# Self-attention with a stack's four heads side by side in the scores, and the maximum as a spare row of the queries

## The edit

- KS is laid out by key tile, with the four heads of a stack side by side in each. In the first attention a score unit is one query tile against one key tile with 4 heads (512 columns), 10 a stack and no longer 16 of 128 to 512 columns. The causal mask is added by a matmul on the diagonal units only, and VectorE takes one plain minimum per head (tensor_reduce), joined over key tiles by a small one. The last attention keeps its units and its fused add and minimum.
- One spare role row of each head holds -1 in the keys and the row's minimum in the queries (QM). QM is made in ps_m: the stack's query rows again, and the minima turned and added to them by matmuls. The matmuls with minus and MT go.
- KS is written by full copies of 128 partitions, with a scale of 1 or 0 and a bias that writes the -1. The clearing of KS and minus on GpSimd goes; its other memsets wait until the normalisation is done. ScalarE makes all copies but two of stack 0, which VectorE makes.
- In the first attention the rotation's partners come from column-swapped weights and not from a swap matmul. Stacks 2 and 3 are built between the first minima's scores. Masks and stack matrices are copied before the normalised input is kept. The biases of the values and of the output are one matmul each.

```diff
+    NC = NT if rope else NT // 2
+    HR = ROLES * dh
+    SHIFT = SHIFT_ROW
+    UNITS = [(t, c) for t in reversed(range(NT)) for c in range(t + 1)] if rope else [(t, g) for t in range(nq) for g in range(STACK)]
+    EACH = len(UNITS)
...
-        QS, KS = st.sb("QS", [P, NSTACK, NQ], F32R), st.sb("KS", [P, NSTACK, STACK, S], F32R)
+        QS, KS = st.sb("QS", [P, NSTACK, NQ], F32R), st.sb("KS", [P, NSTACK, NT, STACK, P], F32R)
+        QM = st.sb("QM", [P, 2, NQ], F32R)
...
+        causal, causalT = (st.sb(n, [P, P], F32R) for n in ("causalr", "causalTr")) if rope else (None, None)
+        junk = None if rope else st.sb("junk", [P, NJUNK, S])
+        least = st.sb("least", [P, 2, NT, NT, STACK]) if rope else None
...
+            if i == 1 and j == 0:
+                for part, src in enumerate((high, low_part)):
+                    ins = pe.matmul(ps_m[:], spread[:, j, i, part, :], src[:, i, 0:n], start=(part == 0), stop=(part == 1))
+                ins.then_inc(stack_copied, 1)
...
             engine.wait_ge(stacked_a, j + 1)
-            engine.wait_ge(stacked_v, j + 1)
+            engine.wait_ge(stacked_v, 1)
+        def by_head(bank):
+            return bank.rearrange("p (c k) -> p c k", c=NT)
...
-                pool.memset(KS[:, 0].bitcast(F32), 0.0).then_inc(k_cleared, 1)
-                pool.memset(low[:], 0.0).then_inc(cleared, 1)
-                pool.memset(minus[:].bitcast(F32), 0.0).then_inc(cleared, 1)
-                pool.memset(VA[:], 0.0).then_inc(cleared, 1)
...
-                for j in range(1, NSTACK):
-                    pool.memset(KS[:, j].bitcast(F32), 0.0).then_inc(k_cleared, 1)
-                pool.wait_ge(k_cleared, NSTACK)
-                if not rope:
+                if rope:
+                    pool.wait_ge(norm.xn_ready, NT)
+                else:
+                    pool.wait_ge(own_ready, 1)
                     gauss = st.piece("gauss").rearrange("p (t s) -> p t s", t=nq)
                     for t in range(nq):
                         pool.tensor_scalar(addend[:, t, :], gauss[:, t, :], st.piece("lam"), -1.0, ALU.mult, ALU.mult).then_inc(addend_ready, 1)
+                    pool.wait_ge(addend_ready, nq)
+                pool.memset(low[:], 0.0).then_inc(cleared, 1)
+                if rope:
+                    pool.wait_ge(cleared, 1)
+                    pool.wait_ge(raw_kept, 1)
+                    pool.tensor_tensor(QT[:], raw[:], st.piece("cos"), ALU.mult).then_inc(cosined, 1)
+                    pool.wait_ge(cosined, 1)
+                pool.memset(VA[:], 0.0).then_inc(cleared, 1)
...
+                if rope:
+                    for n, (name, sem) in enumerate((("wk", k_made), ("wk_swapped", k_made), ("wq", q_made), ("wq_swapped", q_made))):
+                        pe.matmul(ps_p[:, n, :], st.piece(name), norm.xnT[:], start=True, stop=True).then_inc(sem, 1)
+                else:
+                    pe.matmul(ps_p[:, 0, :], st.piece("wk"), norm.xnT[:], start=True, stop=True).then_inc(k_made, 1)
+                    pe.wait_ge(own_ready, 1)
+                    pe.matmul(ps_p[:, 2, 0:NQ], st.piece("wq"), own_q[:], start=True, stop=True).then_inc(q_made, 1)
+                if rows["bv"]:
+                    pe.matmul(ps_o[:].rearrange("p (t d) -> p t d", t=NT), core.ones[:, :],
+                              core.row(rows["bv"]).unsqueeze(1).to_broadcast([1, NT, D]), start=True, stop=False)
...
-                if rope:
-                    for i in (1, 0):
-                        pe.wait_ge(qkv_kept, 2 - i)
-                        pe.matmul(ps_p[:, i, :], st.piece("swap"), raw[:, i, :], start=True, stop=True).then_inc(swapped, 1)
...
+                for i in (1, 0):
+                    for _ in range(WARM_OPEN[1 - i]):
+                        pe.matmul(ps_s[:, 0, :], ident, st.w[:, 0:S], start=True, stop=True)
+                    stack(pe, i, 0)
+                for i in (1, 0):
+                    stack(pe, i, 1)
...
+                    bank, mine = ps_s[:, u % NM, :], QS[:, j, t * P:(t + 1) * P]
+                    if not rope:
+                        ins = pe.matmul(by_head(bank), mine, KS[:, j, :, x, :], start=True, stop=True)
+                    elif x < t:
+                        ins = pe.matmul(bank, mine, KS[:, j, x].rearrange("p g k -> p (g k)"), start=True, stop=True)
+                    else:
+                        if u < EACH:
+                            pe.wait_ge(masks_kept, 2)
+                        pe.matmul(bank, mine, KS[:, j, x].rearrange("p g k -> p (g k)"), start=True, stop=False)
+                        ins = pe.matmul(by_head(bank), identr[:], causal[:].unsqueeze(1).to_broadcast([P, STACK, P]), start=False, stop=True)
+                    ins.then_inc(scored, 1)
...
-                def turn_low(j):
-                    pe.wait_ge(shifted, (j + 1) * EACH)
+                def shift_queries(j):
...
+                    for part, src in enumerate((high, low_part)):
+                        pe.matmul(ps_m[:, 0:NQ], spread[:, j, 0, part, :], src[:, 0, 0:NQ], start=(part == 0), stop=False)
+                    pe.wait_ge(shifted, (j + 1) * EACH)
+                    if rope:
+                        pe.wait_ge(lowered, (j + 1) * (NT - 1))
                     for t in range(nq):
-                        ins = pe.transpose(ps_m[:, t * P:(t + 1) * P], low[:, j % 2, t, :], ident)
+                        ins = pe.matmul(ps_m[:, t * P:(t + 1) * P], low[:, j % 2, t, :], ident, start=False, stop=(t == nq - 1))
...
-                        pe.wait_ge(masks_kept, 1)
+                        pe.wait_ge(masks_kept, 3 if rope else 1)
...
-                            pe.matmul(bank, KS[:, j, g, k * P:(k + 1) * P], QS[:, j, q0:q0 + nn], start=True, stop=False)
-                        for bank, g in zip(banks, (2 * pair, 2 * pair + 1)):
-                            pe.matmul(bank, minus[:, g, :], MT[:, j % 2, q0:q0 + nn], start=False, stop=False)
+                            pe.matmul(bank, KS[:, j, k, g, :], QM[:, j % 2, q0:q0 + nn], start=True, stop=False)
...
+                scores_until(3)
+                for i in (1, 0):
+                    stack(pe, i, 2)
+                scores_until(5)
+                for i in (1, 0):
+                    stack(pe, i, 3)
                 scores_until(EACH + LEAD)
-                turn_low(0)
+                shift_queries(0)
...
+                act.activation(identr[:], ident, ACT.Copy).then_inc(masks_kept, 1)
+                st.arrive(act)
+                if rope:
+                    act.activation(causal[:], st.piece("causal"), ACT.Copy).then_inc(masks_kept, 1)
+                    act.activation(causalT[:], st.piece("causalT"), ACT.Copy).then_inc(masks_kept, 1)
+                    act.wait_ge(core.stack_loaded, 16)
+                act.activation(spread[:].rearrange("p j i a n -> p (j i a n)"), st.piece("stack"), ACT.Copy).then_inc(stack_kept, 1)
...
-                    keep_matrices()
+                    act.wait_ge(q_made, 1)
+                    act.activation(raw[:], ps_p[:, 2, :], ACT.Copy).then_inc(raw_kept, 1)
+                else:
+                    act.wait_ge(k_made, 1)
+                    act.activation(KT[:], ps_p[:, 0, :], ACT.Identity, bias=st.piece("bk")).then_inc(k_ready, 1)
+                    act.wait_ge(q_made, 1)
+                    act.activation(QT[:], ps_p[:, 2, 0:NQ], ACT.Identity, bias=st.piece("bq")).then_inc(q_ready, 1)
...
+                def keep_stack(j, heads):
+                    act.wait_ge(stack_made, 2 * j + 1)
+                    for g in heads:
+                        act.activation(KS[:, j, :, g, :], by_head(bank_stack(1, j)), ACT.Identity,
+                                       bias=core.const("shift_row")[:, g:g + 1], scale=core.const("stack_of")[:, g:g + 1])
+                    act.wait_ge(stack_made, 2 * j + 2)
+                    act.activation(QS[:, j, :], bank_stack(0, j), ACT.Copy).then_inc(stacked_a, 1)
+                keep_stack(0, (0, 1))
+                for j in range(1, NSTACK):
+                    keep_stack(j, range(STACK))
+                    if j == 1 and not rope:
+                        act.wait_ge(addT_ready, 1)
+                        act.activation(addT_high[:], addT[:], ACT.Copy).then_inc(addT_kept, 1)
...
-                    own_tiles(dve, chain, core)
...
-                    cosine(1)
+                    dve.wait_ge(k_made, 1)
+                    chain.done(dve.tensor_tensor(KT[:], ps_p[:, 0, :], st.piece("cos"), ALU.mult))
                     sine(1)
-                    cosine(0)
-                    keep_low(dve, 1)
+                    dve.wait_ge(cosined, 1)
                     sine(0)
-                    keep_low(dve, 0)
-                else:
-                    keep_low(dve, 1)
-                    keep_low(dve, 0)
...
+                keep_low(dve, 1)
+                keep_low(dve, 0)
+                dve.wait_ge(stack_copied, 1)
+                for g in (2, 3):
```

(67 more changed lines are left out.)

118 lines of the change are left out of this document (24 added, 94 removed).

## What the kernel has to compute

```python
def _L0_attn_ref(x, Wq, Wk, Wv, Wo):          # 16 heads of 8
    q, k, v = (proj(Wq), proj(Wk), proj(Wv))
    q = _apply_rope(q, cos, sin)              # pairs (even, odd) turned by an angle
    k = _apply_rope(k, cos, sin)
    scores = jnp.einsum('bhqd,bhkd->bhqk', q, k) * scale
    scores = jnp.where(causal[None, None], scores, -jnp.inf)
    attn = jax.nn.softmax(scores, axis=-1)
    out = jnp.einsum('bhqk,bhkd->bhqd', attn, v)
    return jnp.einsum('bsd,ed->bse', out, Wo)
...
def _L3_attn_ref(x, Wq, bq, Wk, bk, Wv, bv, Wo, bo, prior_lambda):   # 16 heads of 8
    scores = jnp.einsum('bhqd,bhkd->bhqk', Q, K) / math.sqrt(hd)
    scores = scores + prior_lambda * _gaussian_mask(Lx)[None, None, :, :]
    attn = jax.nn.softmax(scores, axis=-1)
    out = jnp.einsum('bhqk,bhkd->bhqd', attn, V)
    return out @ Wo.T + bo
...
x = x + _L0_attn_ref(_layernorm(x), ...)      # sublayer 0
...
x = x + _L3_attn_ref(_layernorm(x), ...)      # sublayer 9
```

## Baseline

| | |
|---|---|
| time, median of 3 runs | 1145.87 us (1136.85 to 1150.13) |
| profiled execution, its time / span of the slowest core | 1140.69 / 1138.9 us |
| spans of the 8 cores | 1109.3 to 1138.9 us |
| busy: PE, DVE, ACT, POOL | 964.1 (85%), 702.4 (62%), 415.8 (37%), 346.3 us (30%) |
| first attention | about 9.5 to 117 us of the span |
| last attention | about 982 to 1073 us |
| 34 to 48 us (minima of stack 0): PE, DVE busy; granted clock | 9.60, 11.56 of 14 us; 0.65 |
| 62 to 96 us: PE, DVE busy; granted clock | 30.23, 15.91 of 34 us; 1.00 |
| 1011 to 1022 us (minima of stack 0): PE, DVE busy; granted clock | 8.63, 8.82 of 11 us; 0.53 |
| 1022 to 1054 us: PE, DVE busy; granted clock | 31.02, 13.44 of 32 us; 1.00 |
| L1097 DVE TENSOR_REDUCE mx<-ps_s, 128x616, in another stage | 0.80 us each |

### Its profile

How to read it: one execution, slowest core, us unless ns; L and a number is a source line. 1 busy time by engine, 2 the same in 40 slices (tenths; PEclk the granted TensorE clock), 3 DMA queues, 4 the chain that set the end, 5 groups by cost and what they waited for, 6 DMA issues and landing times. The chain is left out here.

```text
span 1138.9 us, 16990 instructions; the slowest of 8 cores (1109.3 to 1138.9 us)
## 1 busy us (share of the span) xinstructions
PE 964.1 (85%) x5422; PEld 751.3 (66%) x5422; DVE 702.4 (62%) x2653; ACT 415.8 (37%) x984; POOL 346.3 (30%) x599
## 2 busy tenths in 40 slices
PE   5788889879989887797787969899998889789887
PEld 2466667556869765466566757777776768558667
DVE  4642545456622259999999999996562521554154
ACT  2334224223234345453443434333331344323324
POOL 4000222213021114545455455544362021410123
PEclk9799879989989999997898979767559879869978
DMA  4000300203020000000000000000003020000110
GB/s 114 1 1 1 111 21 1 75 14 135 1 106 2 10 1 1 1 1 1 1 1 1 1 1 1 1 1 2 0 1 151 1 84 1 10 1 1 74 52 5
DMA packets 2825, 28.21 MB, mean 25 GB/s; under 512 B 561, under 2 KB 817, under 8 KB 1586
## 3 DMA queue, kind: packets, MB, share of 16 engines
q1 hardware_dynamic: 2738, 27.13, 6.6%
HBM read 27.00 MB, written 0.13 MB: 24 GB/s over the span
## 5 line engine op out<-in xcount | busy, mean ns | idle before, releaser
L2293 DVE MAX8 top<-arena_even 128x8 f32<-128x192 f32 (+30 forms) x473 | 162.6, 383 | 0.0
L2298 DVE MATCH_REPLACE8 arena_even<-top,arena_even 128x264 f32<-128x264 f32 (+46 forms) x409 | 152.7, 379 | 0.0
L2071 PE MATMUL ps_c<-arena_odd 128*128 128x128 f32 (+1 forms) x448 | 90.1, 338 | 18.7 <-ACT AT L2208 11.6
L233 POOL TENSOR_TENSOR ln_rstd<-ln_var,consts 128x1 f32<-128x1 f32 x48 | 25.2, 551 | 247.9 <-DVE ln_var L193 247.9
L2071 PEld LDWEIGHTS ps_c<-arena_odd 128*128 128x128 f32 (+1 forms) x448 | 63.0, 197 | 34.7 <-issue 17.4
L1418 DVE SCALAR_TENSOR_TENSOR X<-ps_y,cw,X 128x128 f32<-128x128 f32 x90 | 25.4, 343 | 83.6 <-PE ps_y L1256 83.6
L2188 ACT ACTIVATE arena_odd<-Dk,nb 128x264 f32<-128x264 f32 (+31 forms) x64 | 36.0, 563 | 99.4 <-POOL Dk L1993 99.2
L1991 POOL TENSOR_SCALAR Dk<-Dt,kth 128x520 f32<-128x520 f32 (+24 forms) x25 | 49.3, 1973 | 71.7 <-DVE kth L2309 71.7
L2000 POOL TENSOR_TENSOR rden<-den,consts 128x1 f32<-128x1 f32 x64 | 35.7, 558 | 104.5 <-ACT arena_odd L2188 86.6
L2049 PE MATMUL ps_m<-arena_even 128*128 128x264 f32 (+55 forms) x112 | 50.3, 538 | 14.2 <-ACT arena_even L2162 14.2
L648 ACT ACTIVATE PT<-ps_p 128x1024 f32<-128x1024 f32 (+3 forms) x48 | 39.0, 812 | 59.5 <-PE ps_p L525 31.9
(11 more groups left out here) (393 smaller groups left out, 2407.6 us busy)
## 6 DMA issues: line engine op xcount, KB each, us to landing
arena_even<-w_dram SPq DMA_DIRECT2D x1, 4180.0 KB, 12.9
arena_odd<-w_dram SPq DMA_DIRECT2D x1, 4100.0 KB, 13.7
arena_odd<-w_dram SPq DMA_DIRECT2D x1, 3460.0 KB, 11.1
arena_even<-w_dram SPq DMA_DIRECT2D x1, 3076.0 KB, 12.8
arena_even<-w_dram SPq DMA_DIRECT2D x1, 2944.0 KB, 9.7
arena_odd<-w_dram SPq DMA_DIRECT2D x1, 2306.0 KB, 8.9
arena_even<-w_dram SPq DMA_DIRECT2D x1, 2057.5 KB, 8.0
arena_even<-w_dram SPq DMA_DIRECT2D x1, 1153.5 KB, 9.3
```

The source lines that it names most:

```text
L2071: ins = pe.matmul(ps_c[0:r, n % 2, x * P:(x + 1) * P], A[:, g % 4, cols], post[:, g % 4, :], start=True, stop=True)
L2293: dve.max(eight(g, r, half), source(g, r, half)).then_inc(step[g % 2], 1)
L2298: dve.match_replace(source(g, 1, half), eight(g, r, half), source(g, r, half), -BIG).then_inc(step[g % 2], 1)
```

## On the chip

New time over old: 0.9485, so faster.

The kernel after takes 1089.69 us (median of 4, 1076.69 to 1097.76) against 1148.0 us before (1136.85 to 1179.7), a ratio of 0.9485 with a 95% interval of 0.9345 to 0.9625. It is faster by 5.1%, 58 us, about twice the 27 us that were forecast. The mean span of the eight cores fell from 1125.3 to 1068.8 us: 22.3 us in the first attention, 25.4 in the last, 2.3 in the stage behind the first, 4.9 in the seventh stage, which spreads from 456 to 490 us over the cores of both kernels and is not touched, and 1.6 in all others. So 8.8 us of the 56.5 lie in stages that the change does not touch.

A forecast was written before the change was run, and what follows sets the result against it. It took TensorE as mostly waiting in both attentions' openings and nearly always busy in their steady parts. Gains of 9.5 + 6 + 8 + 3.5 = 27 us take 1145.87 to 1119 us, 8 in 10 between 1108 and 1130.

The forecast's parts named there:

- Opening of the last attention: Last self-attention, stretch where TensorE mostly waits: first transposed score expected 9 to 10 us earlier, 9.5 in the sum.
- its way to "slower": Both openings: ScalarE's copies and new waits hold them up at lower clock, 7 us more each, about 1150 us; chance 0.02.
- The stall itself: Last attention's opening: fourth normalisation takes 4.47 us beside GpSimd's clearing, about 4.1 us to gain; little back in the first.
- Copies on ScalarE set the pace: Last attention's opening: after the change, four 0.6 us copies of a stack, on ScalarE alone, set the pace.
- Opening of the first attention: First self-attention, up to the first transposed score (49.83): expected about 8 us earlier, though little of the stall comes back.
- its two reasons: First attention's opening: swap matmuls and most stack copies leave the path of the first minimum (37.86).
- Steady part of the first attention: First attention, where TensorE is nearly always busy: dropped matmuls mostly paid back by diagonal masks and rebuilt queries; 3.5 us gained.
- Steady part of the last attention: Last attention, TensorE busy 31.02 of 32.00 us: 32 dropped pairs, 7.7 us, less about 1.7 for rebuilt queries; 6 us gained.
- The pair at 0.24 us: Last attention's steady part: a pair of matmuls with the minima takes 0.24 us at full clock; 32 dropped, 7.7 us.
- The 1.7 us for rebuilt queries: Last attention's steady part: rebuilding the shifted queries costs about 1.7 us against the 7.7 us dropped.

## Looking back

### Why the gain was twice what was predicted

**The main cause.** The change gave 22.3 us in the first self-attention and 25.4 us in the last. The largest part that one run sets apart is the work dropped from TensorE: with matmuls of zeros put in their place, the two attentions took 8.9 and 7.7 us more. What made the gain so much larger than the forecast is that the opening of the last attention had been running at half clock behind a stall (putting the stall back cost 4.5 us on top of its own 3.8), and that the steady part of the first held 5.0 us of waits for minima although it looked busy. Before, TensorE spent 31 to 34 us of the last attention and 21 to 31 us of the first at 1.2 GHz; after, 0 to 2 and 0 to 7 us.

Of the some 30 us between forecast (27) and result (56.5 in mean spans), 11.0 lie in the steady part of the first attention, 7.0 in the opening of the last, 1.7 in its steady part, less 1.1 in the opening of the first; 2.5 lie behind the last exponentials, where the forecast had nothing, and 8.8 in other stages, where it said that nothing changes. The kernels have the same code in those stages. The 4.9 us of the seventh stage are within its spread over the cores (456 to 490 us in both kernels), and nothing here says more of the other 3.9.

**Opening of the last attention: 9.5 us forecast, 16.5 measured; the failed step.** The forecast priced the stall beside GpSimd's clearing at its own 4.1 us. That length was right (the normalised, transposed input is kept 8.2 us after the start before and 3.9 after), but it was priced as if what follows ran at the same speed. TensorE sat idle through the stall, and the work behind it ran at a granted clock of 0.58. With the clearing put back into the changed kernel, the stall cost 3.8 us and the same work behind it 13.1 us instead of 8.6, another 4.5 us. With only the clearing moved in the kernel before, this attention got 8.5 us shorter (up to 1.1 us of it for a second instruction of VectorE that ran beside a memset); with idle stretches only filled with useless matmuls, and every wait and the 4.47 us kept, it got 6.6 us shorter (up to 1.5 us of it because that second instruction now began just ahead of the memset and was not held). Where the stall was put back into the changed kernel this second instruction ran free, so its 4.5 us are the price of the clock alone. The rows for this were at hand before the forecast: the table of the kernel before had 0.53 for the minima of stack 0, and the prediction read it as a fact of the place and not as a cost. It even used the lower clock as its way to "slower" and not as something that the change could remove.

**The stall itself: right.** GpSimd's clearing and VectorE's fourth normalisation begin 0.1 us apart, and the 0.35 us instruction takes 4.47 us. With the clearing moved it takes 0.34; with other clearing put back, 4.01. By the Trainium skill, GPSIMD Engine Reference, section Specifications, GpSimd shares its SBUF interfaces with VectorE and contends with it in some of its modes. The traces agree on the contention: 4.47 us beside memsets, 0.34 without. That little of this comes back in the first attention was right too: the input is kept after 9.0 us against 8.6, and putting the clearing back there cost 0.3 us, since ScalarE waits for the stack matrices anyway. It is the new order of ScalarE's copies that gives this up: with only the clearing moved in the kernel before, the input was kept after 4.5 us there.

**Copies on ScalarE set the pace: right, and the order mattered.** In the last attention the queries with the minima are kept right behind ScalarE's last copy of a stack, and the stretch from the first minimum to the first transposed score did not shrink (8.3 us before, 9.1 after). The gain lies ahead of it. With all stacks built ahead of the first score, the first transposed score came 3.1 us later in the last attention and 5.3 us in the first.

**Opening of the first attention: 8 us forecast, 6.9 measured.** The size was near, and of its two reasons the runs bear one out: stack copies that leave the path of the first minimum. With all stacks built first again, 5.3 us of the gain were lost, part of them to a clock that fell on some cores. What the swap matmuls gave was not tried by itself. The half clock in the minima of stack 0 before did not hang on the long idle stretch of the normalisation: with that stretch filled, the clock still fell there, after TensorE had been busy 0.96 and 1.00 us of two stretches of 1.5 us, in short pieces. The forecast had this lower clock at nothing here too.

**Steady part of the first attention: 3.5 us forecast, 14.5 measured; the larger failed step.** The forecast took the dropped matmuls (2.4 us a stack, 9.6 in all) as mostly paid back by diagonal masks and rebuilt queries, 6.1 us. The dropped matmuls were near: zeros in their place made this part 8.7 us longer. Three things were wrong. The additions were mis-sized: the work on ps_m rose by 2.9 us (3.93 to 6.86) for rebuilt queries, but the masks cost nothing on balance, since ten full scores and four masks a stack keep TensorE no longer than sixteen scores of 128 to 512 columns did (13.79 us in 39 matmuls against 14.68 in 44, part of the latter at the lower clock; 17.94 in 88 with one head a unit in the changed kernel). The forecast took "busy" for "bound": 5.0 us of that part were waits of TensorE for minima, 0.5 us after. The packed units, 10 of 512 columns for 16 of 128 to 512, removed most of them: with one head a unit in the changed kernel 3.6 us of waits came back and this attention took 10.5 us more. And 5.5 to 12.5 us of this part ran at the lower clock before and nothing after, worth up to 4 us by the median of the granted share (0.93 of 61.2 us); that last price is read from rows and was not isolated by a run.

**Steady part of the last attention: 6 us forecast, 7.7 measured.** The pair at 0.24 us was right: the zeros cost 7.7 us against 7.7 reckoned. The 1.7 us for rebuilt queries were right as well: the work on ps_m rose from 2.26 to 3.84 us. They were made up for by something that the forecast did not have, at least in part by the clock: 1.0 to 2.8 us of this part ran at 1.2 GHz before and nothing after, worth up to half of that.

**The clock rule.** By the Trainium skill, TensorE: Matmul & The Clock Gate, section HAM oscillation, a wait between bursts of matmuls lets TensorE fall to half rate so that the next burst starts cold. The last attention agrees: TensorE was idle 4.3 us for the fourth normalisation, up to 990.06 us, and the granted clock was 0.50 from 987.5 to 1004 us. The rule was not applied in the forecast; on it, removing the stall is worth the slow work behind it as well. The first attention shows that the clock can also fall in a run of short waits.

**What stays open.** Which part of the change holds the clock up in the minima of stack 0 of the first attention: the wider units, the stack matmuls laid between them, or the shorter idle time ahead. With all stacks built first it fell there on three of the four cores read (for 3.4 to 12.8 us), with units of one head on three of eight (2.9 to 6.8 us), and no run took all three away. About 5 us of the last attention's opening (16.5 less the 8.3 of the clearing and the 3.1 of the order of stacks) was read from the timeline and not tried one by one: one bias matmul for four, the copy of its own queries at 0.35 us for 1.94, the split of copies. The 2.5 us behind the last exponentials were not tried either; on most cores 2.7 to 4.3 us of these stretches ran at the lower clock before.

### What to carry to other kernels

Read the granted clock of each stretch beside its busy share: an idle stretch of TensorE can cost itself and then part of the work behind it. Here a stall of about 4 us was worth 8.3 to 8.5 us where dense work followed it, and 0.3 us where another engine's wait hid it. Keep GpSimd's memsets away from VectorE's one-input fp32 work on the critical path; one wait put ahead of them was worth some 14 us here (ratio 0.9875). A stretch that is over 90% busy can still hold short waits of an engine pair that hand small units to each other; fewer, fuller units removed most of them here.

### What the runs showed of the hardware that was not expected

- A VectorE tensor_scalar of 128x128 fp32 (0.35 us) beside memsets on GpSimd looks held until a memset ends, and not slowed by a share. Before, it took 4.47 us and was done at 990.01 us, when the memset that ran from 988.12 to 989.92 had ended, the fourth of a train without a gap. With 4.0 us of memsets beside it, it took 4.01 us and was done 0.08 us after the last of them. One of 128x256, 0.35 us without memsets, took 1.94 us beside one of 1.81 us and was done at 993.22 us, 0.15 us after that one ended, though the next memset had begun. The scalar_tensor_tensor of 128x256 with two inputs that followed it took 0.48 us beside that next memset, as it did without one. It had begun 0.01 us behind the memset; in the run with filler matmuls it began 0.13 us ahead of one and took 0.35 us. Why the normalisation was let through only behind the fourth memset and this one behind the first, no run shows.
- The same idle time does not always cost the clock. In the changed kernel two cores kept TensorE idle for 3.80 and 3.77 us ahead of the projections; the first stayed at full clock and the second went to half. Each line is given for the first core and then for the second:

```profile
16.82 2.04 PE L442 MATMUL ps_p<-xnT,arena_even 128*128 128x512 f32 x2 [3.80 <-ACT xnT L253]
```

```profile
16.44 2.04 PE L442 MATMUL ps_p<-xnT,arena_even 128*128 128x512 f32 x2 [3.77 <-ACT xnT L253]
```

```profile
17.00:18.50 1.50, 1.50 (x2) 0.63 (x3) 0.00 (x0) 0.00 (x0) 0.00 (x0) 1.00 0.00 0
```

```profile
17.00:18.50 1.50, 1.50 (x3) 0.55 (x2) 0.00 (x0) 0.00 (x0) 0.00 (x0) 0.50 0.00 0
```

- Short waits also came with the lower clock: with the long idle stretch filled, it fell at 37.5 us, after TensorE had been busy 0.96 and 1.00 of 1.50 us in pieces with waits of 0.15 to 0.54 us between them (and once idle for 1.55 us, 6.5 us before), and stayed down for 17 us.
